# Raw mask tiles of layer 1: loaded at the end of layer 0, bounded by GpSimd before the norm

### What is the reference?

```python
# layer 0: latents x (B,512,512) attend to ctx (B,1601,512) and to themselves, 16 heads of 32
attn = softmax(where(mask, q @ k.T / 32, -inf)) @ v
y = attn @ out_w + out_b + residual
out = y * rsqrt(mean(y*y) + eps) * postnorm_w                  # the norm
x = gelu(out @ mlp_w1 + b1) @ mlp_w2 + b2 + residual           # the MLP, 512 -> 2048 -> 512
# layer 1: 32 query heads of 16 on 8 key heads, keys and values from ctx
scores = q @ k.T / 4 + encoder_attention_mask                  # (B,1,512,1601), f32
x = layernorm(softmax(scores) @ v @ Wo + bo + x) * gamma + beta
```

### Which lines change?

The load of the four raw mask tiles leaves the middle's DMA list, where it stood behind the sixth pair of MLP weight tiles and `wq1`, and goes into that of layer 0, ahead of the loads of the output weights. There it waits for the third group's row sums and for the last query projection. In GpSimd's program of the middle the four bounding instructions move from behind the power to ahead of it.

```diff
+    s_raw = sem("l1_maskP_in0")
...
-        sp.wait_ge(s_m, m_uses[("Y", H0 // 4 - 2)])
+        sp.wait_ge(s_m, max(m_uses[("Y", H0 // 4 - 2)], m_uses[("Q", H0 // 4 - 1)]))
+        early = len(PE_KT) - RAW_LATE
+        sp.dma_start(hT[:, 0:early, S:S + 2 * L], ios["maskP"][:, 0:early, :]).then_inc(s_raw, 16)
         for half in range(2):
             sp.dma_start(wv[:, 2 * half:2 * half + 2, :], ios["wo0"][:, 2 * half:2 * half + 2, :]).then_inc(s_wo_mid[half], 16)
...
                 sp.dma_start(wq1[:, :, :], ios["wq1"]).then_inc(s_wq1, 16)
-                early = len(PE_KT) - RAW_LATE
-                sp.dma_start(keep["hT"][:, 0:early, N1:N1 + 2 * L], ios["maskP"][:, 0:early, :]).then_inc(s_mp[0], 16)
...
         pool.memset(V1[:, :, :, D1:2 * D1], 1.0).then_inc(s_one, 1)
         pool.memset(mhalf[:, :], -0.5).then_inc(s_half, 1)
+        for raw in raw_masks(keep)[0:len(PE_KT) - RAW_LATE]:
+            pool.wait_ge(s_mp[0], 16)
+            pool.tensor_scalar(raw, raw, LOWEST, None, ALU.max).then_inc(s_low, 1)
         pool.wait_ge(s_half, 1)
         pool.wait_ge(s_rs, 1)
         pool.tensor_tensor(rs[:, :], rs[:, :], mhalf[:, :], ALU.pow).then_inc(s_rs, 1)
-        for raw in raw_masks(keep)[0:len(PE_KT) - RAW_LATE]:
-            pool.wait_ge(s_mp[0], 16)
-            pool.tensor_scalar(raw, raw, LOWEST, None, ALU.max).then_inc(s_low, 1)
```

### What did one profiled run look like?

How to read it: one execution, slowest core, us unless ns; L and a number is a source line. 1 busy time by engine, 2 the same in 40 slices (tenths; PEclk the granted TensorE clock), 3 DMA queues, 4 the chain that set the end, 5 groups by cost and what they waited for, 6 DMA issues and landing times. The chain is left out here.

```text
span 553.3 us, 9874 instructions; the slowest of 8 cores (548.0 to 553.3 us)
## 1 busy us (share of the span) xinstructions
PE 509.8 (92%) x3500; PEld 338.2 (61%) x3500; DVE 381.0 (69%) x1008; ACT 302.1 (55%) x407; POOL 275.5 (50%) x154
## 2 busy tenths in 40 slices
PE   2699999999899999999989989889999999999893
PEld 1588797887666676664679967564545455454331
DVE  0555225448777877734599845978898998998755
ACT  0422221217656656672232322079999899899970
POOL 0311111207889979993050031438869659677411
PEclk9799999999999999999999989979999999999998
DMA  8941158613635535701967734924042240400000
GB/s 203 282 157 57 59 128 194 181 47 95 137 93 133 139 72 135 207 2 58 272 224 198 238 42 60 182 90 45 17 61 30 32 55 7 46 2 0 2 1 38
DMA packets 27342, 55.64 MB, mean 101 GB/s; under 512 B 4781, under 2 KB 16878, under 8 KB 25374
## 3 DMA queue, kind: packets, MB, share of 16 engines
q1 hardware_dynamic: 20190, 47.75, 37.3%
q10 hardware_dynamic: 7104, 7.26, 4.2%
HBM read 36.11 MB, written 7.02 MB: 78 GB/s over the span
## 5 line engine op out<-in xcount | busy, mean ns | idle before, releaser
L1642 DVE CUSTOM_DVE_ANT_0 tile_b<-l_psR,maskN 128x400 f32<-128x400 f32 (+1 forms) x256 | 132.7, 570 | 19.7 <-PE l_psR L1741 18.7
L1557 POOL TENSOR_TENSOR l_pt<-l_pt,l_maskT 128x1024 f32<-128x1024 f32 x50 | 118.0, 2401 | 53.2 <-ACT l_pt L1597 53.2
L861 DVE TENSOR_REDUCE l_acc<-l_psR 128x1 f32<-128x424 f32 (+1 forms) x160 | 87.2, 590 | 22.1 <-PE l_psR L969 21.6
L706 POOL TENSOR_TENSOR l_pair_sums<-l_pt 128x1024 f32<-128x1024 f32 x31 | 73.7, 2383 | 22.7 <-ACT l_pt L798 22.1
L798 ACT ACTIVATE l_pt<-l_psB 128x1024 f32<-128x1024 f32 x64 | 65.4, 1026 | 26.9 <-PE l_psO L1008 11.8
L1741 PE MATMUL l_psR<-split_w,qst 64*128 64x400 f32 (+1 forms) x256 | 74.3, 417 | 5.5 <-DVE l_acc L1642 2.5
L1612 ACT ACTIVATE l_pt<-l_pt 128x1024 f32<-128x1024 f32 (+1 forms) x73 | 75.6, 1063 | 1.4 <-POOL l_pt L1557 0.4
L1741 PEld LDWEIGHTS l_psR<-split_w,qst 64*128 64x128 f32 x256 | 37.9, 186 | 58.8 <-DVE l_acc L1642 48.5
L697 POOL TENSOR_TENSOR l_tok<-hT,l_tok 128x1024 fp32r<-128x1024 f32 (+1 forms) x9 | 18.3, 2028 | 91.2 <-ACT l_tok L774 91.2
L1794 PE MATMUL l_psO<-l_pt,V 128*32 128x512 f32 (+1 forms) x416 | 58.7, 604 | 0.1
L969 PE MATMUL l_psR<-l_kst,l_qst 128*128 128x424 f32 (+1 forms) x160 | 52.5, 385 | 4.6 <-issue 1.7
(11 more groups left out here) (157 smaller groups left out, 805.0 us busy)
## 6 DMA issues: line engine op xcount, KB each, us to landing
l_kst<-l_later_keys SPq DMA_DIRECT2D x36, 264.1 KB, 4.5
mid_w<-in_w SPq DMA_DIRECT2D x32, 256.0 KB, 4.0
l_later_keys<-tile_c ACTq DMA_DIRECT2D x21, 256.0 KB, 3.8
split_w<-proj SPq DMA_DIRECT2D x48, 100.1 KB, 3.8
l_kst<-proj SPq DMA_DIRECT2D x12, 264.1 KB, 4.3
l_qst<-proj SPq DMA_DIRECT2D x64, 32.0 KB, 2.2
maskN<-in_maskN SPq DMA_DIRECT2D x2, 800.5 KB, 8.8
hT<-in_ctxT SPq DMA_DIRECT2D x2, 800.0 KB, 16.7
```

The lines of the kernel that those rows point to most:

```text
L706: pool.tensor_tensor(pair_sums[:, i, :], pt[:, (full - 1) % NPT0, :], pt[:, full % NPT0, :], ALU.add).then_inc(s_pairs, 1)
L861: dve.tensor_reduce(acc[:, h % 2, qt, c:c + 1], psR[:, ring[at] % NR, 0:w], AX.X, ALU.max).then_inc(s_red, 1)
L1557: pool.tensor_tensor(probabilities(n, r), probabilities(n, r), mask_of(t, r), ALU.add).then_inc(s_padd, 1)
L1642: dve.tensor_tensor_reduce(junk[:, n % 2, 0:hi - lo], bank(at)[:, 0:hi - lo], maskN[:, qt % QT, lo:hi], 1.0, -3e38, ALU.add, ALU.max, acc[ ...
```

### How fast was the old version?

| | us |
|---|---|
| median of 3 runs (lowest to highest) | 555.46 (553.74 to 556.75) |
| the profiled execution | 555.06 |
| span of its slowest core (all: 548.0 to 553.3) | 553.3 |
| TensorE busy | 509.8 (92%) |
| VectorE busy | 381.0 (69%) |
| ScalarE busy | 302.1 (55%) |
| GpSimd busy | 275.5 (50%) |
| load of the raw mask, issue to landing, one of 1024 KB | 12.9 |
| bounding of the four tiles, mean of one | 1.76 |

### Did it help?

The edit hardly moved the run time (-0.33%).

| | before | after |
|---|---|---|
| median, us (lowest to highest) | 556.11 (553.74 to 574.77), 20 runs | 554.44 (553.05 to 555.97), 20 runs |
| ratio, 95% interval | | 0.9967 (0.9955 to 0.9979) |
| the profiled execution, us | 555.06 | 554.09 |
| its spans by core, us | 548.0 to 553.3 | 546.6 to 552.3 |
| TensorE, VectorE, GpSimd busy, us | 509.8, 381.0, 275.5 | 510.9, 379.6, 274.8 |

The change makes the kernel 0.33% faster: of 556.11 us that is 1.8 us, with an interval of 1.2 to 2.5 us. Three runs, two of the kernel before and one of an experiment, came out disturbed (574.77 us and more); the ratios leave them out.

The account below looks back on a forecast made before the run. The prediction took TensorE to set the MLP's pace as long as VectorE keeps ahead. Its terms, 1.46 - 0.41 - about 0.1 = 0.9 us gained of 555.46 us, gave 554.5 us, range 552.9 to 556.3 us.

Parts of the forecast that it names:

- What the bounding costs the MLP: In the MLP, GpSimd's bounding slows VectorE's low parts: three steps take 9.89 us instead of 8.43 us, costing 1.46 us.
- The bounding fits into GpSimd's idle time ahead of the power: Before the power GpSimd idles 8.84 us; 6.97 us of bounding would end at 269.9 us, 1.9 us before the power.
- the strongest way to the other side: Slowed GpSimd ends its bounding after 271.76 us, holding the norm up by 2 us on every core: 556.5 us.
- The load is out of the way at the end of layer 0: Mask load issued while the queues are nearly empty; output weights behind it still land in time.
- some 30 us earlier: How much earlier than before the mask load would be issued.
- VectorE's work up to the power lies on the path: Ahead of the power, the cast at 268.92 us overlaps GpSimd and takes about 0.41 us longer, paid in full.
- the key-chunk subtraction beside the norm: Running right behind the power, beside the norm's multiplications, it costs up to 0.4 us, counted as about 0.1 us.
- the cast's term: The 0.41 us subtracted from the gain for the longer cast ahead of the power.

### Why was the prediction right in its direction and mis-sized?

Three terms first. The middle is the stretch between the two attention layers, counted from GpSimd's first memset to the residual addition behind the MLP; a hidden low part is VectorE's instruction on the hidden activations, one in each of the MLP's 16 steps; the key-chunk subtraction is the one GpSimd instruction right behind the bounding and the power in its program.

The main cause of the measured outcome is that GpSimd's bounding of the masks, with the key-chunk subtraction that it pushed into the MLP, held up VectorE's casts and low parts there, and TensorE waited for them: on the slowest core by 4 x 0.41 us and by 0.84 us, of which 1.5 us reached TensorE. With the bounding left out and everything else as before, the load too, the middle of the kernel took 61.78 us instead of 63.24 us and the kernel 0.9968 (0.9949 to 0.9986) of its time; with the change the middle took 61.85 us and the kernel 0.9967 (0.9955 to 0.9979).

- **What the bounding costs the MLP, forecast 1.46 us: right in size, with two readings off.** From the first to the 16th hidden low part the mean of eight cores fell from 42.48 to 41.09 us, by 1.39 us. The forecast took three steps of 9.89 us on one core against 3 x 2.81 us as undisturbed. Undisturbed those early steps take 2.47 us each, because VectorE is still behind and catches up; so the hold-up was 2.48 us. The subtraction from 2.81 us came out all the same: steps shorter than 2.81 us save 1.17 us in all before VectorE waits again, with the hold-up or without, only later with it. And a third of the hold-up, 0.84 us, was not the bounding's but fell under the key-chunk subtraction behind it.
- **The bounding fits into GpSimd's idle time ahead of the power: right.** It took 6.41 us there and ended 1.8 us before the power on the slowest core. So the strongest way to the other side, the norm held up by 2 us, did not come. Even with two more bounding instructions ahead of the power, which delayed it by 1.07 us, the norm's multiplications started 11.87 us behind the middle's first memset on six cores of eight, as without them; on the other two, with the power at 11.2 us, they came 0.06 and 0.09 us later.
- **The load is out of the way at the end of layer 0: right.** On the slowest core it landed 6.4 us after its issue at 229.6 us, and the output weights behind it 7.2 to 7.8 us after theirs, some 23 us before their first use. The forecast's "some 30 us earlier" was 39 us (268.9 us before). But the load was not what cost: with the load left in its place and the bounding left out, the whole gain was there. Moved alone, with the bounding behind the power, the load gave 0.9991 (0.9975 to 1.0007), and the middle took 62.45 us, since the bounding and the key-chunk subtraction then slowed VectorE between the norm and the MLP.
- **VectorE's work up to the power lies on the path, so the cast's delay of 0.41 us is paid: this step failed.** The delay itself came, on the slowest core even twice (0.82 and 0.77 us instead of 0.42 us). It is not paid, because the power (GpSimd's instruction that the norm needs) has slack: behind its last input VectorE takes two value tiles and waits for TensorE at the second. On seven of eight cores before and on all after, the norm's multiplications start 11.87 us behind the memset, whether the power starts 9.0 or 10.8 us behind it; only the core whose power came at 11.6 us shows a wait for GpSimd (0.30 us). The prediction had asked what the power waits for, which is VectorE, and not what else the norm's multiplications wait for. Had the power been on the path, VectorE would have shown a wait for GpSimd right ahead of these multiplications, and on the core that was read before it shows none.
- **Up to 0.4 us, taken as 0.1 us, for the key-chunk subtraction beside the norm: right in size.** One core of eight pays it (1.83 us for the multiplications instead of 1.41 us), a mean of about 0.05 us.

The sum was 1.46 - 0.41 - 0.1, which is 0.95 us and was given as 0.9 us. With the cast's term at nothing and the last at 0.05 us it is 1.4 us, which is what the eight cores show in this stretch (1.39 us). The ratio says 1.8 us with an interval of 1.2 to 2.5 us; the forecast 0.9 us lies below it, 1.4 us in it.

### What carries over to other kernels?

Work of GpSimd that is on no path can still cost where VectorE is nearly the limit: look for VectorE instructions of one shape whose length doubles while GpSimd is busy, and move the GpSimd work to where VectorE has slack. Slack is read at the instruction that uses the result: here the wait for TensorE right ahead of the norm's multiplications left the power, which ended 1.33 us before them, free to come later. What stands behind the late instruction comes later too, though: with the power 1.07 us later, the key-chunk subtraction behind it fell onto the multiplications and cost 0.54 us. And here it paid to keep such GpSimd work in small instructions where it had to overlap: one long one made TensorE stand still, and its clock fell.

### What did the hardware show that was not expected?

- Four GpSimd instructions of 512 columns, back to back for 6.97 us, held VectorE up by about 0.41 us each; one of 2048 columns, 5.83 us long, held it up by 4.82 us (3.44 us at a low part with two inputs in SBUF, 1.38 us at the cast behind it), and the middle took 4.8 us longer, in part by TensorE's lower clock. On one core the cast came first under the long instruction and was held up by 5.18 us, until that instruction ended. Small pieces let VectorE in between. What the hardware does at the borders was not tried.
- In or behind a standstill of 2.7 to 5.0 us TensorE's granted clock fell from 1.00 to 0.50 on all eight cores of the run with the one long instruction; after the waits of 0.22 and 0.65 us of the kernel before it stayed at 1.00.
- Not every instruction was hit. In the kernel before, on seven cores of eight, one cast or low part that began 0.06 to 0.60 us behind the start of a bounding instruction paid 0.41 us, and the others under the same instruction took their usual time; the weight subtraction (two inputs, 512 columns) took 0.69 us throughout. On the eighth core it began 0.34 to 0.41 us behind those starts and took 0.97 to 0.98 us each time. Under the key-chunk subtraction it took 1.41 us, with the one long instruction ahead of it. Which one pays depends on what starts when, and the rule for it stays open.
